# Attention's first step on plain fp32 operands, and the rotation's halves swapped by DMA, in an eight-core decoder layer

## The chip, the cores and the metric

The kernel runs on the eight cores of one Trainium2 chip. Every core runs the same program on its own data; the cores don't talk to each other. The metric is the device time of one execution in microseconds (us), as the slowest core has it. Engines are called as in the profile: PE (TensorE, with its weight loads shown as PEld), DVE (VectorE), ACT (ScalarE), POOL (GpSimd) and SP (SyncE, which here only issues DMAs).

## What is computed

One decoder layer on x of shape 4 x 256 x 256 in fp32, cut to what matters:

```
x = x + attention(layernorm(x))          # 16 query heads, 4 key/value heads, D = 128, window 128
x = x + cross(layernorm(x))              # rounded to fp8 steps, times ctx, plus bias
x = x + experts(layernorm(x))            # 32 experts, the best 4 of each token

def rotate_half(x): x1, x2 = split(x, 2, axis=-1); return concatenate([-x2, x1])
def apply_rope(u, sin, cos): return u * cos + rotate_half(u) * sin       # u = q and k

scores = einsum(q, k) / sqrt(D), masked to a band; probs = softmax(scores); out = (probs @ v) @ wo
```

Accuracy is kept by splitting: a matmul of fp32 operands is made of three on halves, high x high, high x low and low x high, where the high half is the operand rounded to the matmul's type (`F32R`) and the low half what is left.

## The kernel before

**Stages.** Each core computes attention for all four batches, which it takes in an order of its own, then the second and third stage for its 128 rows. Attention runs in 16 steps `s` (4 batches x 4 key heads). A step has its projections: the unit `("K", s, 0)` (128 x 256) and the units `("Q", s, 0)` and `("Q", s, 1)` (two heads each, 128 x 512). Per batch there are also two units X (transposes of the normalised rows) and two units V. All units pass through the two PSUM banks of `proj_ps` in turn, so that a unit waits until the one two places before it is freed (`proj_free`).

**The loop.** Work is pipelined over `turn`, with an order written out by hand for each engine. In turn t, PE computes scores of step t, values of t-2, the output projection of t-4 (`project_out`), transposes of the probabilities of t-1 and the projections K and Q of t+2. DVE takes the scores' maxima, lowers the halves and forms `row_inv` (`inverse_sums`, the reciprocal of the sums of step t); ACT does the exponentials (`exps`) and the high halves; POOL multiplies the probabilities by `row_inv` (`normalise`, in two parts) and lowers q (`query_low`). Engines take their instructions in program order.

**The rotation.** ACT copies the halves of a unit from PSUM to the other half's partitions of `swap` (lines 796 and 797). DVE multiplies the bank by the cosine into `k_rot` or `q_rot` (lines 1043 and 1046) and frees it. POOL multiplies `swap` by the signed sine (lines 1467 and 1471), and DVE adds it to `k_rot` or `q_rot` (line 1063, `rotate`).

**Weights.** The ten pieces of weights (128 x 1024 each) pass through two buffers `stage`: SP loads one when the piece two before it has been lowered, ACT writes the high half (line 776), DVE (five of them) or POOL (line 1458) the low half. `wk` and `wq0` come first, and the first step needs both halves of both. The experts' weights come in eight chunks: two are loaded at turn 9, three when all projections are done, three when the last output projection is done; each part of a chunk (gate, up, down) is split by ACT (line 894) and lowered by POOL or DVE (line 420, `low_on_dve` says which).

**Filling matmuls.** Line 617 multiplies ones by ones, to no purpose but to keep PE busy: three times at the start, twice after the first transposes and once after the first K.

## Time and profile before

| | us |
|---|---|
| median of three runs | 288.02 |
| lowest and highest | 287.23, 288.09 |
| the profiled execution | 287.1 |
| its span on the slowest core (core 1), which the page shows | 285.3 |
| spans of the eight cores | 282.8 to 285.3 |

The page gives each engine's busy time, the span in 40 slices of 7.1 us, and the groups of instructions by line. A PE that is shown busy is not at its peak, since a matmul's record covers its latency too: in the middle of the kernel records of 0.28 us start 0.12 us apart. What a stage costs is therefore read from the starts of like work in the chain of waits and in the timeline, not from busy time.

### The profile page before, as it was taken

Reading aid. Unit: us, or ns where it says so; the run is one execution under the profiler, and the core shown is the slowest. Engines: PE = TensorE matmul, PEld = TensorE weight load, DVE = VectorE, ACT = ScalarE, POOL = GpSimd, SP = SyncE. Lnnn points to the kernel's source line nnn. Section 1 sums busy time; section 2 is a strip of 40 time slices with the busy share of each in tenths; the row PEclk is TensorE's granted clock in tenths of the full one; section 3 lists DMA queues with packets and bytes.
Section 4 is the critical chain, followed back from the end, with each engine's and each line's share of the span. In section 5 each row is a group of like instructions: output and inputs, shape, how many; then the busy total and the mean of one; then the engine's idle time right before and its main releaser. Section 6 shows DMA issues by size and latency. Waiting matters only on the chain.

```text
span 285.3 us, 5689 instructions; the slowest of 8 cores (282.8 to 285.3 us)
## 1 busy us (share of the span) xinstructions
PE 263.5 (92%) x1838; PEld 240.7 (84%) x1838; DVE 242.4 (85%) x651; ACT 216.4 (76%) x558; POOL 189.9 (67%) x158
## 2 busy tenths in 40 slices
PE   5769689799999999999979999999999989999996
PEld 2558478798998999899979998999999888789895
DVE  1559969999989999799999997989998776767973
ACT  1477689999999989697869896977978879067631
POOL 0048659956799895668778674769576759319930
PEclk9597979999999999999999999999999999999999
DMA  6895312000020000000008000000068000580000
GB/s 147 285 243 164 110 39 74 2 0 3 1 77 0 0 2 1 2 1 2 0 1 314 19 3 0 3 0 0 2 209 290 1 2 0 176 319 4 1 2 20
DMA packets 4781, 17.99 MB, mean 63 GB/s; under 512 B 912, under 2 KB 1808, under 8 KB 3600
## 3 DMA queue, kind: packets, MB, share of 16 engines
q1 hardware_dynamic: 4752, 17.63, 19.6%
q8 instruction: 15, 0.25, 0.3%
q14 instruction: 14, 0.11, 0.1%
HBM read 17.50 MB, written 0.13 MB: 62 GB/s over the span
## 4 chain that ended last, share of the span: by engine, by line
PE 66%; DVE 16%; ACT 9%; issue 5%; DMA 2%; POOL 0%; DVEq 0%; ACTq 0%; POOLq 0%
PE proj_ps L484 18%; PE acc_ps L484 10%; PE o_ps L484 10%; PE score_ps L484 6%; PE pt_ps L550 5%; PE score_ps L537 3%; PE gate_ps L687 3%; PE acc L484 3%; PE up_ps L484 3%; ACT probs L837 2%; DVE q_rot L1063 2%; PE gate_ps L484 2%; DMA x_res<-x_in 2%; DVE q_rot L1046 2%; DVE low_middle L420 2%
## 5 line engine op out<-in xcount | busy, mean ns | idle before, releaser
L837 ACT ACTIVATE probs<-probs,row_max 128x128 f32<-128x128 f32 (+1 forms) x128 | 57.2, 450 | 7.7 <-DVE row_max L1082 6.9
L1498 POOL TENSOR_TENSOR probs<-probs,row_inv 128x512 f32<-128x512 f32 (+1 forms) x32 | 47.9, 1499 | 9.0 <-DVE row_inv L1105 9.0
L484 PE MATMUL proj_ps<-xnt_hi,proj_hi 128*128 128x256 f32 x160 | 49.4, 309 | 4.3 <-DVE q_rot L1046 2.3
L1471 POOL TENSOR_TENSOR swap<-swap,sin_sb 128x512 f32<-128x512 f32 x32 | 46.1, 1442 | 10.0 <-ACT swap L797 9.9
L484 PE MATMUL proj_ps<-xnt_hi,proj_lo 128*128 128x256 f32 x160 | 46.9, 293 | 0.0
L484 PE MATMUL proj_ps<-xnt_lo,proj_hi 128*128 128x256 f32 x160 | 46.8, 293 | 0.0
L1063 DVE TENSOR_TENSOR q_rot<-q_rot,swap 128x512 f32<-128x512 f32 x32 | 40.2, 1255 | 0.1
L484 PEld LDWEIGHTS proj_ps<-xnt_hi,proj_hi 128*128 128x128 f32 x160 | 32.4, 203 | 6.0 <-DVE q_rot L1046 2.7
L484 PE MATMUL acc_ps<-out_hi,o_hi 128*128 128x256 f32 x120 | 33.8, 282 | 0.0
L1467 POOL TENSOR_TENSOR swap<-swap,sin_sb 128x256 f32<-128x256 f32 x16 | 13.1, 820 | 30.7 <-ACT swap L797 30.7
L484 PE MATMUL acc_ps<-out_lo,o_hi 128*128 128x256 f32 x120 | 33.6, 280 | 0.0
L484 PE MATMUL acc_ps<-out_hi,o_lo 128*128 128x256 f32 x120 | 33.5, 279 | 0.0
L484 PEld LDWEIGHTS proj_ps<-xnt_lo,proj_hi 128*128 128x128 f32 x160 | 32.2, 201 | 0.5 <-issue 0.5
L1020 DVE TENSOR_TENSOR pt_lo<-pt_ps,pt_hi 128x512 fp32r<-128x512 f32 x48 | 32.6, 680 | 0.0
L796 ACT ACTIVATE swap<-proj_ps 64x512 f32<-64x512 f32 (+1 forms) x48 | 25.1, 524 | 9.7 <-PE proj_ps L484 8.7
L484 PEld LDWEIGHTS proj_ps<-xnt_hi,proj_lo 128*128 128x128 f32 x160 | 32.2, 201 | 0.0
L1488 POOL TENSOR_TENSOR q_lo<-q_rot,q_hi 128x256 fp32r<-128x256 f32 x32 | 26.3, 825 | 7.6 <-ACT q_hi L827 7.5
L550 PE MATMUL pt_ps<-ident,probs 128*128 128x128 f32 x192 | 28.7, 273 | 2.7 <-POOL probs L1498 1.4
L550 PEld LDWEIGHTS pt_ps<-ident,probs 128*128 128x128 f32 x192 | 23.1, 140 | 7.1 <-POOL probs L1498 1.8
L537 PE MATMUL score_ps<-k_rot,q_rot 128*128 128x128 f32 x128 | 25.0, 276 | 3.3 <-DVE row_max L1082 1.9
L849 ACT ACTIVATE pt_hi<-pt_ps 128x512 fp32r<-128x512 f32 x48 | 27.9, 586 | 0.0
L1046 DVE TENSOR_TENSOR q_rot<-proj_ps,cos_sb 128x512 f32<-128x512 f32 x32 | 21.9, 684 | 5.8 <-ACT swap L797 5.6
(250 smaller groups left out, 824.1 us busy)
## 6 DMA issues: line engine op xcount, KB each, us to landing
raw_middle<-expert_in SPq DMA_DIRECT2D x3, 1152.0 KB, 11.3
raw_end<-expert_in SPq DMA_DIRECT2D x3, 1152.0 KB, 11.6
raw_early<-expert_in SPq DMA_DIRECT2D x2, 1152.0 KB, 9.3
stage<-wq_in SPq DMA_DIRECT2D x4, 512.0 KB, 4.8
stage<-wo_in SPq DMA_DIRECT2D x4, 512.0 KB, 4.2
x_res<-x_in SPq DMA_DIRECT2D x4, 256.0 KB, 6.6
ctx_raw<-ctx_in SPq DMA_DIRECT2D x1, 1024.0 KB, 8.9
stage<-wk_in SPq DMA_DIRECT2D x1, 512.0 KB, 6.8
```

The source lines that it names most:

```text
L484: last = nc.tensor.matmul(dst, a, b_, start=start and n == 0, stop=stop and n == 2, skip_group_check=skip)
L537: nc.tensor.matmul(bank[:, 0:W], q_rot[:, 0, s % 2, h, :], k_rot[:, s % 2, 0:W], start=True, stop=True)
L550: last = nc.tensor.transpose(pt_ps[:, m % 2, h * W:(h + 1) * W], probs[:, s % 2, h, c * W:(c + 1) * W], ident[:])
L796: nc.scalar.activation(swap[0:P // 2, j, 0:n], bank[P // 2:P, 0:n], ACT.Copy)
L837: last = nc.scalar.activation(p, p, ACT.Exp, bias=row_max[:, s % 2, h, blk:blk + 1], scale=-1.0, accum_out=row_sum[:, s % 2, h, blk:blk + 1])
L849: nc.scalar.activation(pt_hi[:, c, :], pt_ps[:, m % 2, :], ACT.Copy).then_inc(pt_hi_done, 1)
L1020: return nc.vector.tensor_tensor(dst, src, hi.bitcast(F32), ALU.subtract)
L1046: nc.vector.tensor_tensor(q_rot[:, :, which % 2, 2 * t:2 * t + 2, :].rearrange("p b a n -> p a b n"), bank.rearrange("p (a b n) -> p a b n ...
L1063: nc.vector.tensor_tensor(dst, dst, add, ALU.add).then_inc(rope_done, 1)
L1471: nc.gpsimd.tensor_tensor(v, v, sin_sb[:].unsqueeze(1).to_broadcast([P, 2, T]), ALU.mult).then_inc(rope_sin, 1)
L1488: nc.gpsimd.tensor_tensor(q_lo[:, s % 2, hs, :], q_rot[:, 1, s % 2, hs, :], q_hi[:, s % 2, hs, :].bitcast(F32), ALU.subtract).then_inc(q_l ...
L1498: nc.gpsimd.tensor_tensor(p, p, inv, ALU.mult).then_inc(prob_norm, 1)
```

## The change

The first step (batch 0, `which == 0`) is projected with plain fp32 matmuls from the unsplit weights and from `xnt_plain`, a copy of the transposed rows; the halves of these rows are then made from that copy. Weights have a buffer each (`proj_raw`, `out_raw`, which share their place with the low halves), so that SP issues the first six at once. `wk` is lowered on DVE after the first K, `wq0` and `wv` on POOL. PE gets eight filling matmuls at the start, one after the transposes, none after the first K. From step 2 on (`BY_SCALAR = 2`) DVE multiplies the bank by the cosine and by the sine (into `turned`) and frees it; SP issues two DMAs that swap the halves of `turned` into `swap`; POOL subtracts `swap` from `k_rot` or `q_rot`. Context, chunks 0 and 1 and some rows are loaded later, chunks in three parts. In the last stage POOL lowers chunk 4's up part in DVE's place, and `down` does the six matmuls with `h_hi` before it waits for `h_lo`.

```diff
+BY_SCALAR = 2
-WARM_START, WARM_NORMED, WARM_KEY = 3, 2, 1
+WARM_START, WARM_NORMED = 8, 1
-    low_on_dve = {(c, DOWN) for c in range(TURN_CHUNKS, CHUNKS)} | {(4, UP)}
+    low_on_dve = {(c, DOWN) for c in range(TURN_CHUNKS, CHUNKS)}
...
+                def swap_halves(unit):
+                    kind, which, t = unit
+                    j, n = (0, T) if kind == "K" else (1 + t, 2 * T)
+                    sp.wait_ge(proj_free, freed(unit_no[unit]))
+                    sp.wait_ge(rope_done, 3 * (which - 1) + j + 1)
+                    sp.dma_start(swap[0:P // 2, j, 0:n], turned[P // 2:P, j, 0:n]).then_inc(swapped[j], 16)
+                    sp.dma_start(swap[P // 2:P, j, 0:n], turned[0:P // 2, j, 0:n]).then_inc(swapped[j], 16)
...
-                for b in range(1, B):
-                    load_x(b)
-                for name in split_order[2:4]:
-                    load_piece(name)
-                sp.dma_start(ctx_raw[:], ctx_in).then_inc(ctx_loaded, 16)
+                load_piece("wq1")
+                load_piece("wv")
+                load_x(1)
+                load_piece("wq2")
+                load_piece("wq3")
...
+                for s in range(BY_SCALAR, STEPS):
+                    for part, unit in enumerate((("K", s, 0), ("Q", s, 0), ("Q", s, 1))):
+                        swap_halves(unit)
+                        if s == 12:
+                            sp.wait_ge(ctx_rounded, 1)
+                            load_part(0, part)
+                    if s < 5:
+                        load_piece(f"wo{s - 1}")
+                    if s == 5:
+                        sp.dma_start(ctx_raw[:], ctx_in).then_inc(ctx_loaded, 16)
+                sp.wait_ge(rope_done, 3 * STEPS)
+                for c in range(1, EARLY_CHUNKS + MIDDLE_CHUNKS):
                     load_chunk(c)
...
+                        dve.wait_ge(proj_full, u + 1)
+                        dve.wait_ge(score_full, 4 * (which - 1))
+                        wait(dve, swapped[j], 32 * (which - BY_SCALAR))
+                        cosine(unit)
+                        if kind == "K":
+                            last = nc.vector.tensor_tensor(turned[:, 0, 0:T], bank[:, 0:T], sin_sb[:], ALU.mult)
+                        else:
+                            last = nc.vector.tensor_tensor(turned[:, j, :].rearrange("p (a n) -> p a n", a=2),
+                                                           bank.rearrange("p (a n) -> p a n", a=2),
+                                                           sin_sb[:].unsqueeze(1).to_broadcast([P, 2, T]), ALU.mult)
+                        last.then_inc(proj_free, 1)
...
+                    pool.wait_ge(proj_free, freed(unit_no[unit]))
+                    pool.wait_ge(swapped[j], 32 * (which - BY_SCALAR + 1))
...
+                    nc.gpsimd.tensor_tensor(dst, dst, turn_, ALU.subtract).then_inc(rope_done, 1)
```

**PE at the start.** The first rows of PE's program, from the filling matmuls to the first step's projections, before:

```order
L617 MATMUL pt_ps<-probs 128x384 x3
L498 MATMUL proj_ps<-ident,xn 128x128 x4
L617 MATMUL pt_ps<-probs 128x384 x2
L484 MATMUL proj_ps<-xnt_hi,proj_hi 128x256
L484 MATMUL proj_ps<-xnt_lo,proj_hi 128x256
```

and after:

```order
L673 MATMUL pt_ps<-probs 128x384 x8
L553 MATMUL proj_ps<-ident,xn 128x128 x4
L673 MATMUL pt_ps<-probs 128x384
L536 MATMUL proj_ps<-xnt_plain,proj_raw 128x256 x10
L518 MATMUL proj_ps<-xnt_hi,proj_hi 128x256
```

Ten plain matmuls stand where thirty on halves stood, and they read neither half of the rows nor of the weights.

**POOL in turns 0 and 1.** `probs<-probs,row_inv` are the two parts of `normalise`, `proj_lo` a piece of weights that is lowered, `q_lo` is `query_low`. Before, with the waits in brackets:

```order
L1498 TENSOR_TENSOR probs<-probs,row_inv 128x4x128 [waits recip_done]
L1458 TENSOR_TENSOR proj_lo<-stage,proj_hi 128x1024 [waits weight_hi]
L1498 TENSOR_TENSOR probs<-probs,row_inv 128x4x256 [waits recip_done]
L1471 TENSOR_TENSOR swap<-swap,sin_sb 128x512 [waits proj_act]
L1467 TENSOR_TENSOR swap<-swap,sin_sb 128x256 [waits proj_act]
L1488 TENSOR_TENSOR q_lo<-q_rot,q_hi 128x256 [waits rope_hi]
L1471 TENSOR_TENSOR swap<-swap,sin_sb 128x512 [waits proj_act]
L1498 TENSOR_TENSOR probs<-probs,row_inv 128x4x128 [waits recip_done]
L1488 TENSOR_TENSOR q_lo<-q_rot,q_hi 128x256 [waits rope_hi]
L1498 TENSOR_TENSOR probs<-probs,row_inv 128x4x256 [waits recip_done]
```

and after:

```order
L1602 TENSOR_TENSOR probs<-probs,row_inv 128x4x128 [waits recip_done]
L1542 TENSOR_TENSOR proj_lo<-proj_raw,proj_hi 128x1024 [waits piece_high5]
L1602 TENSOR_TENSOR probs<-probs,row_inv 128x4x256 [waits recip_done]
L1572 TENSOR_TENSOR k_rot<-k_rot,swap 128x256 [waits swapped0,proj_free,rope_done]
L1572 TENSOR_TENSOR q_rot<-q_rot,swap 128x2x2x128 [waits swapped1,proj_free]
L1572 TENSOR_TENSOR q_rot<-q_rot,swap 128x2x2x128 [waits swapped2,proj_free]
L1592 TENSOR_TENSOR q_lo<-q_rot,q_hi 128x256 [waits rope_hi] x2
L1602 TENSOR_TENSOR probs<-probs,row_inv 128x4x128 [waits recip_done]
L1542 TENSOR_TENSOR proj_lo<-proj_raw,proj_hi 128x1024 [waits proj_full,piece_high2]
L1602 TENSOR_TENSOR probs<-probs,row_inv 128x4x256 [waits recip_done]
```

The three multiplications by the sine have become the last step of the rotation; all three, and both `q_lo`, now stand between one step's `normalise` and the next one's, and a further piece is lowered in turn 1 (and in turn 2).

**ACT from the second exponentials of turn 1 on.** Each pair `probs,row_sum` is one head's `exps`; after:

```order
L894 ACTIVATE q_hi<-q_rot 128x256 [waits rope_done] x2
L904 ACTIVATE probs,row_sum<-probs,row_max 128x128 [waits score_max]
L904 ACTIVATE probs,row_sum<-probs,row_max 128x256
L904 ACTIVATE probs,row_sum<-probs,row_max 128x128 [waits score_max]
L904 ACTIVATE probs,row_sum<-probs,row_max 128x256
```

and the same stretch, one turn on, before:

```order
L827 ACTIVATE q_hi<-q_rot 128x256 [waits rope_done]
L796 ACTIVATE swap<-proj_ps 64x256 [waits rope_done,proj_full]
L797 ACTIVATE swap<-proj_ps 64x256
L837 ACTIVATE probs,row_sum<-probs,row_max 128x128 [waits score_max]
L837 ACTIVATE probs,row_sum<-probs,row_max 128x256
L796 ACTIVATE swap<-proj_ps 64x512 [waits rope_done,proj_full]
L797 ACTIVATE swap<-proj_ps 64x512
L837 ACTIVATE probs,row_sum<-probs,row_max 128x128 [waits score_max]
L837 ACTIVATE probs,row_sum<-probs,row_max 128x256
```

The copies into `swap` are gone, and both `q_hi` of the next step stand ahead of this step's last two exponentials.

## Rows read from the trace of the kernel before

**Rows 1.** The page: busy us, share of the span and instructions by engine.

```profile
PE 263.5 (92%) x1838; PEld 240.7 (84%) x1838; DVE 242.4 (85%) x651; ACT 216.4 (76%) x558; POOL 189.9 (67%) x158
```

**Rows 2.** Stretches: their length, busy us (instructions) of PE, PEld, DVE, ACT, POOL; granted clock, DMA share, GB/s.

```profile
0.00:41.30 41.30, 30.49 (x148) 24.91 (x148) 27.68 (x58) 23.89 (x50) 17.39 (x20) 0.83 0.60 171
41.30:86.70 45.40, 41.81 (x305) 38.19 (x306) 42.82 (x122) 43.59 (x124) 36.60 (x30) 1.00 0.09 25
```

**Rows 3.** The chain of waits (start, us, what): turn 7's start, then output projections.

```profile
112.93 0.22 PE score_ps L537 x2
...
129.19 2.83 PE acc_ps L484 x24
...
156.06 2.83 PE acc_ps L484 x24
...
195.51 2.83 PE acc_ps L484 x24
...
207.67 2.83 PE acc_ps L484 x24
```

**Rows 4.** Timeline of DVE: start, us, line, instruction, [idle before and releaser]; selected.

```profile
11.57 1.23 DVE L1020 TENSOR_TENSOR proj_lo<-stage,proj_hi 128x1024 fp32r<-128x1024 f32 x1 [0.51 <-ACT proj_hi L776]
14.85 0.43 DVE L1043 TENSOR_TENSOR k_rot<-proj_ps,cos_sb 128x256 f32<-128x256 f32 x1 [2.05 <-ACT swap L797]
...
26.84 0.68 DVE L1046 TENSOR_TENSOR q_rot<-proj_ps,cos_sb 128x512 f32<-128x512 f32 x1
...
37.56 0.41 DVE L1043 TENSOR_TENSOR k_rot<-proj_ps,cos_sb 128x256 f32<-128x256 f32 x1
37.90 0.41 DVE L1070 TENSOR_TENSOR k_lo<-k_rot,k_hi 128x256 fp32r<-128x256 f32 x1
...
41.29 0.19 DVE L1105 RECIPROCAL row_inv<-row_sum 128x8 f32<-128x8 f32 x1
```

**Rows 5.** Groups by line and shape: count, busy us, mean ns, idle before and releaser.

```profile
L1471 POOL TENSOR_TENSOR swap<-swap,sin_sb 128x512 f32<-128x512 f32 x32 | 46.1, 1442 | 10.0 <-ACT swap L797 9.9
L1063 DVE TENSOR_TENSOR q_rot<-q_rot,swap 128x512 f32<-128x512 f32 x32 | 40.2, 1255 | 0.1
L1498 POOL TENSOR_TENSOR probs<-probs,row_inv 128x1024 f32<-128x1024 f32 x16 | 31.3, 1954 | 0.0
L1488 POOL TENSOR_TENSOR q_lo<-q_rot,q_hi 128x256 fp32r<-128x256 f32 x32 | 26.3, 825 | 7.6 <-ACT q_hi L827 7.5
L1046 DVE TENSOR_TENSOR q_rot<-proj_ps,cos_sb 128x512 f32<-128x512 f32 x32 | 21.9, 684 | 5.8 <-ACT swap L797 5.6
L1063 DVE TENSOR_TENSOR k_rot<-k_rot,swap 128x256 f32<-128x256 f32 x16 | 15.0, 939 | 0.0
L827 ACT ACTIVATE q_hi<-q_rot 128x256 fp32r<-128x256 f32 x32 | 13.3, 416 | 2.5 <-DVE q_rot L1063 2.0
L1467 POOL TENSOR_TENSOR swap<-swap,sin_sb 128x256 f32<-128x256 f32 x16 | 13.1, 820 | 30.7 <-ACT swap L797 30.7
L1458 POOL TENSOR_TENSOR out_lo<-stage,out_hi 128x1024 fp32r<-128x1024 f32 x4 | 9.6, 2396 | 2.4 <-DVE proj_lo L1020 2.4
```

**Rows 6.** One line: min/median/max ns of DVE's rotation of Q.

```profile
L1063 DVE TENSOR_TENSOR q_rot<-q_rot,swap x32: 680/1143/2584, 21.5 to 215.1; 128x512 f32<-128x512 f32 x32
```

**Rows 7.** DMA issues: count, KB each, median us to landing.

```profile
stage<-wo_in SPq DMA_DIRECT2D x4, 512.0 KB, 4.2
...
out<-res SPq DMA_DIRECT2D x1, 128.0 KB, 1.7
```

**Rows 8.** Timelines (columns as in rows 4): ACT's first copies, POOL after the first reciprocal.

```profile
9.78 0.81 ACT L785 ACTIVATE xnt_hi<-proj_ps 128x256 fp32r<-128x256 f32 x2 [0.72 <-PE proj_ps L498]
...
41.56 1.04 POOL L1498 TENSOR_TENSOR probs<-probs,row_inv 128x512 f32<-128x512 f32 x1 [0.47 <-DVE row_inv L1105]
```

**Rows 9.** The chain of waits again: one head's exponentials, in turn 5.

```profile
95.68 0.99 ACT probs L837 x4
```

**Rows 10.** Timeline of PE in the last stage, at the up part of chunk 4.

```profile
266.60 0.44 PE L484 MATMUL up_ps<-high_rotated,x3t_hi 128*128 128x384 f32 x1 [0.47 <-DVE low_middle L420]
```

More of the change, by code:

```diff
@@ L32 @@
 CHUNK_W = 2 * PART + CB * C
-STAGES = 2
 EARLY_CHUNKS = 2
@@ L302, in bass_decoder_layer @@
         xn_ready = sem("xn_ready")
-        weight_hi = sem("weight_hi")
-        weight_lo = sem("weight_lo")
+        plain_ready = sem("plain_ready")
+        first_high = sem("first_high")
+        first_low = sem("first_low")
+        piece_high = [sem(f"piece_high{n}") for n in range(len(PIECES))]
+        piece_low = [sem(f"piece_low{n}") for n in range(len(PIECES))]
         proj_full = sem("proj_full")
@@ L309, in bass_decoder_layer @@
         rope_done = sem("rope_done")
+        swapped = [sem(f"swapped{j}") for j in range(3)]
         rope_hi = sem("rope_hi")
@@ L491, in proj @@
                     bank = proj_ps[:, u % 2, :]
-                    wait(pe, proj_free, u - 1)
+                    wait(pe, proj_free, freed(u - 2))
+                    if kind in "KQV" and which == 0:
+                        plain_proj(kind, t, bank)
+                        return
                     if kind == "X":
@@ L744, in down @@
                         cols = slice(i * P, (i + 1) * P)
-                        last = mm3(acc[:, 0:C], (h_hi[:, c % 2, cols], h_lo[:, c % 2, cols]), (wh[:, i, :], wl[:, i, :]),
-                                   c == 0 and i == 0, c == CHUNKS - 1 and i == CB - 1)
+                        for n, w in enumerate((wh, wl)):
+                            nc.tensor.matmul(acc[:, 0:C], h_hi[:, c % 2, cols], w[:, i, :],
+                                             start=c == 0 and i == 0 and n == 0, stop=False)
+                    pe.wait_ge(h_lo_done, c + 1)
+                    for i in range(CB):
+                        cols = slice(i * P, (i + 1) * P)
+                        last = nc.tensor.matmul(acc[:, 0:C], h_lo[:, c % 2, cols], wh[:, i, :], start=False,
+                                                stop=c == CHUNKS - 1 and i == CB - 1)
                     last.then_inc(down_done, 1)
@@ L783, in proj @@
                     act.wait_ge(proj_full, u + 1)
-                    if kind == "X":
+                    if kind == "X" and which == 0:
+                        nc.scalar.activation(xnt_plain[:, :, t * P:(t + 1) * P],
+                                             bank[:, 0:C].rearrange("p (a n) -> p a n", a=CC),
+                                             ACT.Copy).then_inc(plain_ready, 1)
+                    elif kind == "X":
                         nc.scalar.activation(xnt_hi[:, :, t * P:(t + 1) * P],
@@ L944, in _ @@
                         split_piece("wo1")
+                    if turn == 2:
+                        split_piece("wo0")
+                    if turn == 1:
+                        split_piece("wv")
                     if turn >= 1:
@@ L950, in _ @@
                         query_high(turn + 1, 0)
-                    key(turn + 2)
+                    if turn >= 1:
+                        query_high(turn + 1, 1)
                     if turn >= 1:
@@ L1022, in lower_piece, with cosine @@
                 def lower_piece(name):
-                    dve.wait_ge(weight_hi, split_no[name] + 1)
-                    lower(w_flat(name, 1), stage[:, split_no[name] % STAGES, :], w_flat(name, 0)).then_inc(weight_lo, 1)
+                    n = piece_no[name]
+                    dve.wait_ge(piece_high[n], 1)
+                    lower(w_flat(name, 1), w_raw(name), w_flat(name, 0)).then_inc(piece_low[n], 1)
+                def cosine(unit):
+                    kind, which, t = unit
+                    bank = proj_ps[:, unit_no[unit] % 2, :]
+                    if kind == "K":
+                        return nc.vector.tensor_tensor(k_rot[:, which % 2, :], bank[:, 0:T], cos_sb[:], ALU.mult)
+                    return nc.vector.tensor_tensor(
+                        q_rot[:, :, which % 2, 2 * t:2 * t + 2, :].rearrange("p b a n -> p a b n"),
+                        bank.rearrange("p (a b n) -> p a b n", a=2, b=TPB),
+                        cos_sb[:].rearrange("p (b n) -> p b n", b=TPB).unsqueeze(1).to_broadcast([P, 2, TPB, W]),
+                        ALU.mult)
                 def proj(unit):
@@ L1575, in _ @@
                         lower_piece("wo3")
+                    if turn == 2:
+                        lower_piece("wo0")
+                    if turn == 1:
+                        lower_piece("wv")
                     if turn == 4:
```

194 lines of the change are left out of this document (107 added, 87 removed).

## The prediction, made before the changed kernel was run

> **What bounds the kernel now.** I read the page's busy times first: PE is busy for 263.5 us of the 285.3, DVE for 242.4, ACT for 216.4 and POOL for 189.9 [rows 1]. That makes PE the bound on average, so the next view is by stretch [rows 2]. Late in the loop the chain of waits lies on PE alone, and two output projections of neighbouring turns start 12.16 us apart, at 195.51 and 207.67 [rows 3]: this is PE's own turn, and nothing done to ACT or DVE shortens it. Up to 41.3 us PE is busy for only 30.5, part of that filling matmuls, at a mean granted clock of 0.83; from 41.3 to 86.7 DVE and ACT are busy for 42.8 and 43.6 of 45.4 [rows 2]. So the time to be won lies ahead of about 100 us, and in the few places later where a turn is longer than PE's 12.16. The reader is to see in the timeline of DVE [rows 4] how the first turns go: DVE waits 2.05 us for the first K's copies, is then nearly without a gap, and reaches the first `row_inv` at 41.29.
>
> **The start.** Now K's matmuls wait for four things: both halves of the rows and of `wk`. With plain operands they wait for the copy of the rows alone. The first K's cosine stands at 14.85 [rows 4]. In the new order ACT's second copy of the transposed rows ends near 10.5, as now [rows 8]; two plain matmuls of 256 columns cost 0.9 us (a score's plain 128 columns take 0.22 [rows 3], so 0.44 for 256; on halves the six took about 0.7), to 11.4; DVE then lowers `wk` in 1.23 [rows 4] and reaches K's cosine near 13.0: 1.85 us earlier. From there to the cosine of the second step's Q (26.84 before) DVE loses the lowering of `wv` (1.2, now POOL's) and about 0.6 of waiting for the halves' copies, but keeps the first two steps' rotations: 14.85 to 26.84 becomes 13.0 to 23.2. The list from there to 37.56 is the same, 10.7 us, to 33.9. Then DVE has the cosine and the sine of K (2 x 0.43), `k_lo` (0.41 [rows 4]) and cosine and sine of Q (2 x 0.68 [rows 5]), 2.6 us, and no longer waits for ACT's copies: **the first `row_inv` comes at 36.5 instead of 41.29**, 4.8 earlier. The eight filling matmuls run while nothing is ready. If they last beyond 9 us, each record costs PE some 0.3 to 0.6.
>
> **The rotation.** Per step DVE loses two rotations of Q at 1.255 and one of K at 0.939, 3.45 us, and gains sine products at 0.684 twice and 0.43 once, 1.80 [rows 4, 5]: 1.65 us less in each of 14 steps. ACT loses its six copies. POOL keeps three operations of the same sizes. In a turn that PE fills these savings are worth nothing. What is new is a ring. POOL's row of work now has `normalise` of step t, in turns 0 to 5 a piece to lower, and then all three rotations of step t+2; ACT's `q_hi` waits for the last of them and stands ahead of the last two exponentials of step t+1; these make `row_inv` of t+1, which POOL's `normalise` waits for. I price one round: 0.47 from `row_inv` to POOL's start [rows 8]; 1.04 and 1.95 for the two parts [rows 5, 8]; 0.82 for K and twice 1.44 for Q, taken from the sine products of the same size [rows 5]; `q_hi` 0.42; two heads' exponentials at 0.99 [rows 9]; the reciprocal 0.19 [rows 4]; 0.1 for hand-overs. That is **9.8 us, and 12.2 with a lowered piece** at 2.40 [rows 5]. The first hides under PE's 12.16; the second governs turns 0 to 3, in which PE has no output projection yet and would be faster.
>
> The subtraction by POOL in place is in no row. The lowest bound for Q is 1.04, POOL's own multiplication of 512 elements [rows 8], the highest twice a `q_lo` of 256, 1.65 [rows 5]; I take 1.44 for the sizes. The swap by DMA isn't either: 1.7 us is what a 128 KB store took, 4.2 a 512 KB load [rows 7], and a unit of Q moves 256 KB by two DMAs; I take 2.2. Nothing can make it free, and it is covered: Q's second product is ready about 2.6 us into a turn, so that its swap is in at 4.8, and POOL gets to it no sooner than 5.
>
> So `row_inv` of step 4 comes at 36.5 + 4 x 12.2 = 85.3; lowering q of step 6, which PE needs for turn 6, is done 10.5 us later (0.47 + 1.04 + 2.40 + 1.95 + 0.82 + 2 x 1.44 + 0.82, and 0.1), at 95.8. Turn 6 is PE's own, 12.2 and 0.2 for two more transposes, and turn 7 starts at 108.2 where it starts at 112.93 now [rows 3]: **-4.7 us**. After turn 5 no piece is lowered, and PE's turn decides again.
>
> **Turns 8 and 9.** Between the output projections at 129.19 and 156.06 lie 26.9 us where two turns of PE, with one small transpose more, take 24.4 [rows 3]. In turn 8 DVE rounds the context besides its other work. With 3.3 us less to do over two turns it can make up all of the 2.4; POOL's part of this sits in the ring and its waits stay. Between 0 and 2.4 I take **-1.8**.
>
> **The last stage.** PE's recorded wait for chunk 4's up part is 0.47 us [rows 10], and a record covers some 0.16 more. Moved to POOL the part is there sooner; POOL's later parts each come one part later and still ahead of PE. `down` gains no more than 0.2 at the very end. I take **-0.6**, between -0.9 and +1.0 (should POOL fall behind). The later loading of chunks 1 to 4 I cost at nothing: it begins when POOL has done the last rotation, in turn 14, and ACT asks for chunk 1 in turn 16. The turn and a half between, over 12 us, are more than the 9.5 that 1152 KB take at the rate of a 512 KB load [rows 7]; the other three follow behind. If the cover is gone, each us of it holds up ACT in the tail of attention.
>
> **The sum.** -4.7 - 1.8 - 0.6 = -7.1. The profiled execution took 287.1, so 280.0; the median of the runs is 0.9 above the profiled one, so **280.9 us**.
>
> **A rule beside the rows.** DVE's rotation of Q, an operation with both inputs in SBUF, takes 0.680 at best and 2.584 at worst [rows 6], while its products out of PSUM keep to a mean of 0.684 [rows 5]. The Trainium skill (SBUF — State Buffer, "SBUF: two separate sides") says that DVE with two SBUF inputs and GpSimd lock one pair of ports against each other for a whole instruction; this case's spread agrees. By that rule POOL's operations go unhindered once DVE's rotations are gone; were that worth a tenth of the 3.7 us of rotations in a round, four rounds would give 1.5 us more.
>
> **The rivals.** *The ring is longer.* POOL's subtraction, with a pattern in four dimensions on both sides, or the hand-overs, cost 1.2 us more per round. Four rounds are 4.8 us: the fill gains nothing, and 285.7 remains. For it: five engines hand over in that ring. Against: every term has a row. *The fill keeps more.* At POOL's low bound the ring has 11.2 us with a piece; four rounds are 4 less, PE's own work leaves about 2.5 of that, and with all of turn 8's 2.4 the time is 277.5. *Slower: the swap's round trip governs every turn.* The maxima of a turn's first head, cosine and sine of Q, the swap, POOL's rotation, `q_hi`, two exponentials and `row_inv` follow each other, 7.1 us without the swap. From 5.1 us of swap on this exceeds 12.16; at 6.6 each of about 13 turns is 1.5 longer, 20 us in all, and the time is 300; the 7.1 won are used up at 5.7. Against it stand 1.7 and 4.2 [rows 7]; for it, that two of the ways go through 64 partitions only and that SP issues in order behind its waits. The Trainium skill (SBUF — State Buffer, "Door 1: The DMA port swizzle" and "The DMA setup-cost knee") has 64 partitions at about half the bandwidth, 218 GB/s, and some 2 us fixed: 2.6 us for 128 KB, an estimate, which no row here shows and which stays below that point. *It doesn't come through.* The first steps' gain is eaten because PE, with nothing ready, falls to the lower clock and the first turns are bound by ACT as now: 287.5.
>
> **How the numbers follow.** Chances: the forecast 0.58, the longer ring 0.18, the fuller fill 0.11, the slow swap 0.07, no effect 0.06. The range from 276 to 286 takes in the first three and leaves out the last two and the edges. A measurement of this kernel can tell about 0.3%, 0.9 us, from no change: faster 0.87, same 0.06, slower 0.07.
>
> **What would show it.** In the new trace: K's first cosine at 13, the first `row_inv` near 36.5 and the fifth near 85; rounds of 12 us up to turn 4 with POOL nearly full; swaps landing in about 2 us; turn 7's first score near 108; 12.16 between later output projections; no wait of PE for chunk 4's up part. It is wrong if POOL waits for the swaps, if `q_hi` holds up ACT by more than the ring allows in late turns, or if PE's clock stays low beyond 40 us.

## The result, and the profile after

The changed kernel takes **291.38 us** (median; 291.32 to 291.62) where the kernel before took 287.62 beside it: a ratio of 1.0129, 95% interval 1.0104 to 1.0154. It is 1.3% slower. The prediction said 280.9 against 288.02, which is 2.5% faster, with a range that ended at 286. In some executions the cores of one half of the chip show a lower granted clock and take about 3 to 10% longer; the times, ratios and means below are those of the others.

The page's busy times [rows 1] are now:

```profile
PE 265.5 (92%) x1830; PEld 240.0 (83%) x1830; DVE 216.8 (75%) x647; ACT 172.1 (59%) x475; POOL 187.7 (65%) x161
```

The work did go away as planned: DVE has 25.6 us less to do, ACT 44.3. The time didn't follow. The stretches show where it went (columns as in rows 2; the cuts are at the first, the fifth and the last `row_inv`):

```profile
0.00:39.70 39.70, 28.78 (x129) 20.95 (x130) 23.47 (x55) 20.77 (x45) 14.74 (x18) 0.96 0.52 139
39.70:91.20 51.50, 45.91 (x321) 41.27 (x320) 36.69 (x122) 32.38 (x102) 40.26 (x34) 0.97 0.38 104
91.20:229.50 138.30, 135.14 (x1022) 127.34 (x1021) 114.34 (x362) 86.97 (x278) 96.36 (x86) 0.99 0.29 73
229.50:289.70 60.20, 55.62 (x365) 50.47 (x363) 42.31 (x109) 32.00 (x53) 36.37 (x23) 1.00 0.32 104
```

The first stretch is 1.6 us shorter than before (41.3). The second, four turns, is 51.5 us where it was 45.4 [rows 2]: 6.1 are lost there, with DVE and ACT busy for 37 and 32 of it, and PE idle for 5.6 (3.6 before) at a granted clock of 0.97 (1.00 before). The clock is not the cause: two cores (2 and 6) were granted 1.00 over these four turns and took 51.4 us, the others 51.5. The third is 0.8 longer, the last 0.9 shorter. Together +4.4, the difference of the spans, 285.3 and 289.7.

What do two engines wait for that have become so idle? These are the two largest of ACT's waits (us in total, times, longest us):

```profile
ACT probs L904 <- DVE row_max L1171: 31.0, 23, 3.0
ACT k_hi L885 <- POOL k_rot L1572: 23.4, 11, 4.3
```

The second did not exist before (the first came to 6.9): ACT copies K's high half only when POOL has rotated K, and in eleven turns it stands still for that. The chain of waits shows what stands behind it, in turn 2:

```profile
63.95 0.21 DVE row_inv L1194
64.16 0.07 issue
64.23 0.48 POOL probs L1602
64.71 0.53 issue
65.23 1.53 POOL out_lo L1542
66.77 0.82 issue
67.59 1.90 POOL probs L1602
69.49 0.70 POOL k_rot L1572
70.19 0.02 issue
70.22 0.03 ACT k_hi L885
70.24 0.29 issue
70.54 0.59 ACT v_hi L856
71.13 0.02 issue
71.15 0.70 DVE v_lo L1088
71.85 0.04 issue
71.90 2.67 PE proj_ps L518 x18
```

Read it from the top: the reciprocal, POOL's first normalising part, the lowered piece, the second part, K's rotation. Only then come ACT's `k_hi` and, queued behind it, ACT's copy of the values, DVE's low half of them, and PE. In another turn the same wait holds ACT's copy of the outputs, and DVE stands still for 3.87 us behind that. Timelines of ACT and of DVE:

```profile
85.63 0.42 ACT L885 ACTIVATE k_hi<-k_rot 128x256 fp32r<-128x256 f32 x1 [4.26 <-POOL k_rot L1572]
85.95 0.58 ACT L924 ACTIVATE o_hi<-o_ps 128x512 fp32r<-128x512 f32 x1
```

```profile
86.56 0.69 DVE L1088 TENSOR_TENSOR o_lo<-o_ps,o_hi 128x512 fp32r<-128x512 f32 x1 [3.87 <-ACT o_hi L924]
```

POOL's rotations, by line and shape (min/median/max ns, first and last start), and the DMAs (KB each, median us to landing):

```profile
L1572 POOL TENSOR_TENSOR q_rot<-q_rot,swap x28: 1270/1293/1307, 45.9 to 217.8; 128x512 f32<-128x512 f32 x28
L1572 POOL TENSOR_TENSOR k_rot<-k_rot,swap x14: 724/741/920, 45.2 to 214.4; 128x256 f32<-128x256 f32 x14
```

```profile
swap<-turned SPq DMA_DIRECT2D x56, 128.0 KB, 2.3
...
proj_raw<-wq_in SPq DMA_DIRECT2D x4, 512.0 KB, 10.6
```

A rotation of Q takes 1.29 us, below the 1.44 of the prediction. A swap's transfer takes 2.3, the way from DVE's product to both halves in place some 3.1 (SP's issues and the transfer, one case in the chain of waits). The loads of `wq` take 10.6 us each (median of four) at the start, where the same loads took 4.8 before: six pieces are now asked for at once.

### The profile page after: what moved, and what is told of

Same layout as the page of the kernel before. It is cut to its first block, busy times and chain, and to the rows that moved or that the text cites. A ratio compares the mean times of both kernels' runs of the same rounds, so it can differ in the third digit from the quotient of the medians.

```text
span 289.7 us, 5690 instructions; the slowest of 8 cores (286.2 to 289.7 us)
## 1 busy us (share of the span) xinstructions
PE 265.5 (92%) x1830; PEld 240.0 (83%) x1830; DVE 216.8 (75%) x647; ACT 172.1 (59%) x475; POOL 187.7 (65%) x161
## 4 chain that ended last, share of the span: by engine, by line
PE 50%; DVE 15%; ACT 13%; issue 7%; POOL 7%; DMA 4%; SPq 2%; ACTq 0%; DVEq 0%; POOLq 0%
PE proj_ps L518 14%; PE acc_ps L518 7%; PE o_ps L518 6%; PE score_ps L518 4%; POOL probs L1602 4%; PE pt_ps L608 4%; ACT probs L904 4%; DMA proj_raw<-wq_in 3%; PE gate_ps L518 3%; PE up_ps L518 3%; PE score_ps L595 2%; ACT o_hi L924 2%; PE acc L802 2%; PE gate_ps L743 2%; ACT pt_hi L916 2%
## 5 line engine op out<-in xcount | busy, mean ns | idle before, releaser
L518 PE MATMUL proj_ps<-xnt_hi,proj_hi 128*128 128x256 f32 x150 | 44.9, 300 | 9.6 <-DVE v_lo L1088 3.5
L1572 POOL TENSOR_TENSOR q_rot<-q_rot,swap 128x512 f32<-128x512 f32 x28 | 35.9, 1290 | 16.9 <-DMA swap<-turned 16.9
L518 PE MATMUL proj_ps<-xnt_hi,proj_lo 128*128 128x256 f32 x150 | 43.4, 289 | 0.0
L518 PE MATMUL proj_ps<-xnt_lo,proj_hi 128*128 128x256 f32 x150 | 43.4, 289 | 0.0
L518 PEld LDWEIGHTS proj_ps<-xnt_hi,proj_hi 128*128 128x128 f32 x150 | 29.4, 196 | 11.9 <-DVE v_lo L1088 4.1
L1088 DVE TENSOR_TENSOR o_lo<-o_ps,o_hi 128x512 fp32r<-128x512 f32 x32 | 22.0, 686 | 22.0 <-ACT o_hi L924 21.9
L518 PE MATMUL acc_ps<-out_lo,o_hi 128*128 128x256 f32 x120 | 33.6, 280 | 0.0
L518 PE MATMUL acc_ps<-out_hi,o_lo 128*128 128x256 f32 x120 | 33.6, 280 | 0.0
L518 PEld LDWEIGHTS proj_ps<-xnt_hi,proj_lo 128*128 128x128 f32 x150 | 29.7, 198 | 0.0
L518 PEld LDWEIGHTS proj_ps<-xnt_lo,proj_hi 128*128 128x128 f32 x150 | 29.5, 197 | 0.0
L1171 DVE CUSTOM_DVE_ANT_0 probs<-score_ps,mask_sb 128x256 f32<-128x256 f32 x64 | 26.8, 418 | 0.0
L904 ACT ACTIVATION_READ_ACCUMULATOR probs<-probs,row_max 128x1 f32 x128 | 24.5, 192 | 0.0
## 6 DMA issues: line engine op xcount, KB each, us to landing
proj_raw<-wq_in SPq DMA_DIRECT2D x4, 512.0 KB, 10.6
```

Source lines behind the costliest of these rows:

```text
L518: last = nc.tensor.matmul(dst, a, b_, start=start and n == 0, stop=stop and n == 2, skip_group_check=skip)
L904: last = nc.scalar.activation(p, p, ACT.Exp, bias=row_max[:, s % 2, h, blk:blk + 1], scale=-1.0, accum_out=row_sum[:, s % 2, h, blk:blk + 1])
L1088: return nc.vector.tensor_tensor(dst, src, hi.bitcast(F32), ALU.subtract)
L1171: nc.vector.tensor_tensor_reduce(probs[:, s % 2, h, W:3 * W], bank[:, W:3 * W], mask_sb[:], -SCALE, 3e38, ALU.add, ALU.min, row_max[:, s % ...
L1572: nc.gpsimd.tensor_tensor(dst, dst, turn_, ALU.subtract).then_inc(rope_done, 1)
```

## The experiments

Fourteen kernels were run, each beside the kernel before. The time is that of the slowest of eight cores, and cores mostly differ by 2 to 5 us in one run. So the last column has the mean of all cores' spans, which is steadier; before has 283.6 to 283.9 there. For one kernel this mean still moves by 0.1 to 0.8 us (standard deviation) from run to run.

| kernel | median us | ratio to before (95%) | cores' mean span |
|---|---|---|---|
| the change | 291.38 | 1.0129 (1.0104 to 1.0154) | 287.8 |
| last stage alone | 286.07 | 0.9949 (0.9928 to 0.9970) | 282.5 |
| start and last stage, old rotation | 287.99 | 1.0006 (0.9988 to 1.0024) | 283.9 |
| the same, two pieces to DVE | 287.44 | 1.0000 (0.9976 to 1.0025) | 284.2 |
| change, no swap | 290.77 | 1.0110 (1.0083 to 1.0136) | 287.3 |
| change, pieces to DVE | 290.76 | 1.0109 (1.0071 to 1.0146) | 286.0 |
| change, ACT's `k_hi` later | 285.89 | 0.9943 (0.9919 to 0.9967) | 282.2 |
| change, K's rotation first | 283.93 | 0.9869 (0.9838 to 0.9899) | 280.6 |
| K first, no swap | 283.94 | 0.9892 (0.9864 to 0.9919) | 280.3 |
| K first, pieces to DVE | 284.2 | 0.9899 (0.9868 to 0.9931) | 280.7 |
| K first, old start | 283.49 | 0.9878 (0.9850 to 0.9905) | 279.7 |
| K first, wq1 split later | 282.99 | 0.9847 (0.9824 to 0.9870) | 279.6 |
| K first, loads paced | 286.17 | 0.9968 (0.9951 to 0.9984) | 282.4 |
| K first, both of these | 283.19 | 0.9848 (0.9819 to 0.9877) | 279.3 |
| K first, both, pieces to DVE | 283.51 | 0.9858 (0.9813 to 0.9904) | 279.5 |

Each kernel was also profiled in one execution, on all eight cores. Where a "mean of the cores" is given for a stretch below, it is from that execution.

### Which part loses: the last stage alone, and the change without its rotation

The theory at this point: the rotation part loses, by ACT's wait for K. The rival: the crowded start and the pieces on POOL do.

Last stage alone, on the kernel before:

```diff
-    low_on_dve = {(c, DOWN) for c in range(TURN_CHUNKS, CHUNKS)} | {(4, UP)}
+    low_on_dve = {(c, DOWN) for c in range(TURN_CHUNKS, CHUNKS)}
...
-                    pe.wait_ge(h_lo_done, c + 1)
+                    pe.wait_ge(h_hi_done, c + 1)
```

> The kernel before, with only the two edits of the last stage: chunk 4's up part is lowered by GpSimd, and the down products take the high halves first and wait for the low half only behind them. In the changed kernel the last stage was 0.9 us shorter than before. If that is worth of these two edits, the time is 286.7 to 287.1 (0.5 to 0.9 below before); if it comes only from the later end of attention (GpSimd and ScalarE had more time to prepare the chunks), it is within 0.3 of before.

Measured: 286.07, 1.5 us below before (0.9 to 2.1), more than either side expected. From the last reciprocal to the end it takes 59.8 us on the mean of the cores, before 61.1, and no core is more than 0.1 off. So 1.2 us of gain are in these edits and not in the later end of attention; the rest lies ahead of the first reciprocal, where the edits change nothing.

The change without its rotation (the lists of ACT, DVE and SP are put back to the old rotation's order as well):

```diff
-BY_SCALAR = 2
+BY_SCALAR = 16
...
-                    key_turned(turn + 2)
-                    query_turned(turn + 2, 0)
                     query_turned(turn + 2, 1)
+                    key_turned(turn + 3)
```

> The changed kernel with the old rotation in all 16 steps: ScalarE swaps the halves while it empties the bank, GpSimd multiplies by the sine, VectorE adds; each engine has these in the old places. The plain first step, the early weight pieces (lowered on GpSimd in turns 0 to 5) and the new order of the last stage stay. If the rotation part is the loss (the handing on from GpSimd's late subtractions to ScalarE and back), this kernel keeps the 1.5 us of the start and the 0.9 us of the last stage and comes to 285 to 287. If the crowded start and the pieces on GpSimd are the loss, the late turns need not change and it stays at 290 to 292.

Measured: 287.99, neither 285 to 287 nor 290 to 292. It lies 3.4 below the change, so most of the loss is the rotation's; but it lies 1.9 above the last stage alone, so **start and moved pieces cost something too**. Its first reciprocal is 1.2 us earlier than before, its fourth 2.8 later, on the slowest core; on the mean of the cores 1.6 earlier and 0.6 later.

### Is it the wait for K, and what makes K late

```diff
                     normalise(turn, 0)
+                    key_turned(turn + 2)
                     if turn == 5:
...
-                    key_turned(turn + 2)
                     query_turned(turn + 2, 0)
```

> The changed kernel with GpSimd's rotation of K moved from behind both normalising parts to between them, ahead of the lowered piece. In the changed kernel ScalarE waits 23.4 us in 11 places for K's rotation, with the values', outputs' and probabilities' copies behind it, and VectorE and PE behind those. If that wait is the loss, it goes, and the time falls by 2 to 4 us, to 287.5 to 289.5. If the length of the ring is what governs turns 0 to 5, moving one operation within it changes nothing but the order: 291 or, since the second normalising part comes 0.8 later, up to 293.

Measured: **283.93, 7.4 us below the change** and 1.3% below the kernel before, from moving one instruction of 0.74 us ahead, in every turn, of POOL's piece and second normalising part. The expectation of 2 to 4 us was too small. The largest of ACT's waits are now

```profile
ACT probs L904 <- DVE row_max L1171: 31.8, 26, 2.9
ACT o_hi L924 <- PE o_ps L518: 14.1, 9, 2.1
ACT q_hi L894 <- POOL q_rot L1572: 10.9, 13, 1.5
```

with none for K; ACT now waits longer for PE's `o_ps`. The stretches (cuts at the same reciprocals):

```profile
0.00:39.40 39.40, 29.84 (x129) 21.95 (x130) 23.52 (x55) 20.77 (x45) 15.12 (x18) 0.91 0.51 140
39.40:86.80 47.40, 43.67 (x315) 40.70 (x314) 38.80 (x123) 33.17 (x102) 40.82 (x34) 0.96 0.43 114
86.80:222.00 135.20, 134.32 (x1027) 127.28 (x1026) 115.78 (x362) 86.99 (x277) 96.95 (x86) 1.00 0.31 75
```

The second is 47.4 (51.5 in the change), the third 135.2 with PE busy for 134.3 of it (138.3 in the change, 137.5 before). So the wait did not cost the first turns alone: on the mean of the cores it took 4.3 us up to the fifth reciprocal and 2.7 between the seventh and the last. Here the granted clock of the second stretch is 0.96, lower than in the change, and the stretch is 4.1 shorter all the same.

The other end of the same wait, in ACT's list:

```diff
-                    if turn >= 1:
-                        key_high(turn + 1)
...
                     pt_half(turn - 1, 0)
+                    if turn >= 1:
+                        key_high(turn + 1)
```

> The changed kernel with GpSimd's order left as it is, and ScalarE's copy of K's high half moved behind o_half(turn-2,0), both value copies and pt_half(turn-1,0). The K rotation is as late as in the changed kernel. If the loss came from what stood behind ScalarE's wait (the copies that PE's next matmuls need), this gives back most of what moving K's rotation did: 284 to 286. If it came from the lateness of K's low half itself, which the scores of the next turn wait for, this gives nothing, or is worse: 290 to 292.

Measured: 285.89, as the first theory had it. K is rotated as late as in the change (5.5 us behind the reciprocal in the first turns), nothing is taken away on any engine, and 5.5 of the 7.4 us come back. So most of the loss is not that K is late. It is what stands behind the instruction that waits for it. The other 1.9 us were not taken apart; ACT still waits 8.4 us for K here, in five places.

The swap left out, so that POOL subtracts the products unswapped and the exchange of the halves is missing:

```diff
-                    sp.dma_start(swap[0:P // 2, j, 0:n], turned[P // 2:P, j, 0:n]).then_inc(swapped[j], 16)
-                    sp.dma_start(swap[P // 2:P, j, 0:n], turned[0:P // 2, j, 0:n]).then_inc(swapped[j], 16)
...
-                        dst, turn_ = k_rot[:, which % 2, :], swap[:, 0, 0:T]
+                        dst, turn_ = k_rot[:, which % 2, :], turned[:, 0, 0:T]
```

> The changed kernel without the DMA swap: GpSimd subtracts the sine products as they stand, unswapped, so this kernel leaves out the exchange of the halves; VectorE's next product waits for the subtraction instead. If the swap's way of 3.1 us (2.2 was priced) governs the turns, the time falls by several us, to 285 or below. If GpSimd's row of work (both normalising parts and a lowered piece ahead of the rotations) sets when K's rotation is done, the swaps are mostly in before GpSimd comes to them and it falls by less than 1.5 us, to 290 or 291.

Measured: 290.8, 0.6 below the change. In the change POOL waited 16.9 us for swaps in ten places; without them it waits longer for ACT's `q_hi` (16.0 in the change), and ACT still for K (its waits, then POOL's):

```profile
ACT k_hi L883 <- POOL k_rot L1569: 20.9, 10, 4.3
```

```profile
POOL q_lo L1589 <- ACT q_hi L892: 28.9, 15, 4.6
```

The pieces, from POOL to DVE, behind the reciprocals:

```diff
-                    if turn == 2:
-                        lower_piece("wo0")
...
                     inverse_sums(turn)
+                    if turn < 6:
+                        lower_piece(("wq3", "wv", "wo0", "wo1", "wo2", "wo3")[turn])
```

> The changed kernel with the six pieces of turns 0 to 5 (wq3, wv, wo0 to wo3) lowered by VectorE (1.23 us each, behind the reciprocal of the turn) and not by GpSimd (2.4 us, between the two normalising parts). The second normalising part and all three rotations of these turns come 2.4 us sooner; GpSimd's list is otherwise as in the changed kernel. If only the pieces push K's rotation behind ScalarE's wait, all of the loss is won back, 284 to 285; if the wait is there without a piece too (turns 6 to 13 lose 1.8 us further, from 3.5 to 5.3), it keeps part of it: 286 to 289.

Measured: 290.76, and 286.0 on the cores' mean. This run is not clear-cut. On the slowest core of the profiled execution the five rounds up to the sixth reciprocal take 57.9 us where the change needs 63.4, so that the pieces do lengthen the rounds; the next two take 33.6 where the change needs 28.7. There DVE waits 1.6 us for ACT's high half of the last piece, and PE 2.8 for DVE (more on this below). The cores' mean keeps 1.8 us of it, the slowest core 0.6. Both ranges expected were too low: with the pieces gone from POOL, ACT still waits for K, 11.6 us in nine places, and what the rounds gain is mostly lost again.

### What bounds the kernel with K's rotation first

Two edits that were shown above, now each on top of K's rotation first: the pieces on DVE, and no swap.

```diff
                     normalise(turn, 0)
+                    key_turned(turn + 2)
...
-                    key_turned(turn + 2)
...
+                        lower_piece(("wq3", "wv", "wo0", "wo1", "wo2", "wo3")[turn])
```

> GpSimd's rotation of K between the normalising parts, and the six pieces on VectorE as well. With K's rotation first the time was 283.9. If GpSimd's ring (12.2 us with a piece, 9.8 without) still sets the pace of turns 0 to 5, taking 2.4 us out of it brings these turns to PE's own pace and the time to 281 to 282.5. If PE or VectorE sets it by now, VectorE's 1.23 us more per turn show and the time is 284 to 285.

```diff
-                    pool.wait_ge(swapped[j], 32 * (which - BY_SCALAR + 1))
```

> GpSimd's rotation of K between the normalising parts (283.9), without the DMA swap: GpSimd subtracts the unswapped products, so this kernel leaves out the exchange of the halves. GpSimd waits 16.2 us for the swaps in 10 places in the kernel with the swap. If a swap of 3.1 us holds up the loop once K's rotation is early, the time falls by 2 us or more, to 282 or below; if GpSimd would only wait for something else instead (PE is busy for 134.3 of 135.2 us between the reciprocals of steps 4 and 14), it falls by less than 1, to 283 to 284.

Measured: 284.2 and 283.94, the numbers of the sides that had the ring and the swap no longer in the way. Swaps that cost nothing bring nothing. The run with the pieces on DVE says less than its number. There the sixth reciprocal comes at 96.6 where it came at 98.2, the seventh at 112.1 in place of 111.9: what the first turns save is gone one turn later. The chain of waits of this kernel shows what takes it:

```profile
97.38 1.06 ACT out_hi L839
...
98.47 1.27 DVE out_lo L1088
99.74 0.60 DVE o_lo L1088
100.34 2.20 DVE amax_row L1299
```

DVE waits for ACT's high half of the sixth piece, lowers it, and then comes to `amax_row`, the maximum of the context, which it takes once, in turn 6, in every version and in the kernel before. PE waits 1.6 us for DVE in this turn (0.6 without the pieces). So it is DVE's list, and not PE's own work, that takes the gain back here.

From the seventh reciprocal to the sixteenth the kernels with K's rotation first take 110.1 us on every core, whatever is done to the pieces, the loads or the start (110.4 without the swap, 112.8 in the change, 111.3 before), with PE busy for 109.9 of the 110.1 on the slowest core of K's rotation first. There PE is the bound, but for turn 8, in which DVE rounds the context and the chain of waits lies mostly on it.

### The start

The old rotation, with two pieces taken from POOL:

```diff
-                    if turn == 2:
-                        lower_piece("wo0")
-                    if turn == 1:
-                        lower_piece("wv")
```

(and the same two calls on DVE, behind the reciprocals of turns 1 and 2)

> The kernel with the plain start, the old rotation and the new last stage (288.0, cores on average 283.9), with one edit: the pieces wv and wo0 are lowered by VectorE behind the reciprocals of turns 1 and 2, not by GpSimd between the normalising parts. In that kernel the first reciprocal is 1.2 us earlier than before and the fourth 2.8 later: turns 1 and 2 are 13.3 and 14.1 us where they are 10.9 and 13.0. If GpSimd's two pieces (2.4 us each) are what eats the start's gain, the fourth reciprocal comes 1.5 to 3 us sooner and the time falls to 285 to 286.5. If the start as such has it (loads for wo0 and x in these turns, the lower clock), it stays at 287.5 to 288.5.

Measured: 287.44, nothing: on the cores' mean 284.2 against 283.9. The three rounds up to the fourth reciprocal take 37.1 us on the mean of the cores, 36.7 with the pieces on POOL and 34.5 before. So these rounds are more than 2 us longer than before, whichever engine lowers the two pieces. DVE and ACT were busy nearly throughout there already [rows 2], and in both kernels ACT has to make the high halves of both pieces there too; that this is why is a reading which no run tests.

The old start, with K's rotation first (which also puts `wq0`, `wq1` and `wv` back to DVE and `wo0` back to POOL ahead of turn 0, and the filling matmuls back to three, two and one):

```diff
-                    if kind in "KQV" and which == 0:
-                        plain_proj(kind, t, bank)
-                        return
```

> The changed kernel with K's rotation between GpSimd's normalising parts (283.9) and the start of the kernel before: the first step's projections on halves, wq0, wq1 and wv lowered by VectorE ahead of the first turn and wo0 by GpSimd there, three filling matmuls; the loads are asked for in the changed kernel's order (wo0 ahead of wq3). The rotation and the last stage are the changed ones. With the plain start the first reciprocal came at 39.4 where it was 41.3 before. If the plain start is worth what that shows, this kernel takes 285.5 to 286.5. If it only puts the work off (wv and wo0 come back in turns 1 and 2, as with the old rotation, where it cost 1.4 us), this kernel takes 283.5 to 284.5 or less.

Measured: 283.49, on the cores' mean 0.9 below the plain start. **The plain first step, with the work that it puts off, is worth nothing here.** The first reciprocal comes at 39.8 with it gone and at 39.4 with it (38.8 and 38.7 on the mean of the cores), so that 1.5 of the 1.9 us are there without it. What brings those (loads that no longer wait for staging, or the third step's rotation gone from the prologue) was not taken apart.

The loads and ACT's order, together and apart:

```diff
-                split_piece("wq1")
                 query(0, 0)
                 query(0, 1)
+                split_piece("wq1")
```

```diff
                     sp.dma_start(dst[:], src).then_inc(tables_loaded, 16)
+                sp.wait_ge(plain_ready, 1)
                 load_piece("wq1")
```

> GpSimd's rotation of K between the normalising parts, and a start less crowded: wq1 and what is loaded behind it are asked for only once the first transposed rows are copied, and ScalarE splits wq1 behind the first step's copies of Q, not ahead of them. If the start lost 3 us to loads that crowd each other and to ScalarE's wait for wq1, 1.5 to 3 us of it come back: 281 to 282.5. If those waits are hidden, or the later loads (x of batch 1, wq2, wq3) now come late, it stays within 1 us of 283.9.

> K's rotation between the normalising parts, and of the start only ScalarE's order: it splits wq1 behind the first step's copies of Q and not ahead of them; all loads are queued at once as in the changed kernel. With this and the paced loads together 283.2 (cores on average 279.3, against 280.5 without either). If ScalarE's wait for wq1 (2.8 us, with Q's copies behind it) is what the start lost, this alone gives 283.0 to 283.4; if it is the crowding of the loads, it gives nothing: 283.7 to 284.2.

> K's rotation between the normalising parts, and of the start only the paced loads: wq1 and what is behind it are asked for once the first transposed rows are copied; ScalarE still splits wq1 ahead of Q's copies. If crowding is what the start lost, 283.0 to 283.4; if ScalarE's order is, wq1 comes later still and Q's copies wait longer for it: 284 to 285.5.

Measured: 283.19 together; ACT's order alone 282.99, what was expected if ACT's wait is the loss; the paced loads alone 286.17, slower than either side had it. ACT's order is worth 0.9 us on the cores' mean (279.6 against 280.6), not much more than the means move. In the profiled executions it shows as a first reciprocal at 37.0 where it was 38.7 on the mean of the cores, and nothing of that is lost later: the way from there to the seventh is 72.2 in both. Pacing alone costs 1.8: ACT, with `wq1` still ahead of Q's copies, now waits for it longer (timeline of ACT in the kernel with paced loads; in the change it was 2.81 us, to 15.73):

```profile
17.00 1.06 ACT L840 ACTIVATE proj_hi<-proj_raw 128x1024 fp32r<-128x1024 f32 x1 [4.21 <-DMA proj_raw<-wq_in]
18.09 0.59 ACT L864 ACTIVATE swap<-proj_ps 64x512 f32<-64x512 f32 x1
```

Whether pacing helps at all behind the better order isn't settled: 279.3 against 279.6.

> All three edits: K's rotation between GpSimd's normalising parts, the start less crowded, and the six pieces of turns 0 to 5 on VectorE. With the first alone 283.9, with the first two 283.2, with the first and third 284.2. If PE's own work sets the time from the fourth turn on, the shorter first turns are given back later, and it is 283 to 284; if the pieces' place had been worth something only behind an earlier start, it is 281 to 282.5.

Measured: 283.51 (ratio 0.9858), as "given back later" had it, and again with DVE's wait for ACT's high half and PE's 1.6 us for DVE in turn 6. The versions at 0.9847 to 0.9878 can't be told apart. One of them, K's rotation first with `wq1` split later, is 1.5% faster than the kernel before and 2.8% faster than the change (0.9847 / 1.0129).

## Why the prediction was wrong, step by step

- **The ring of a round** is the step that failed first. The prediction priced it through Q: `q_hi` waits for the last of three rotations, two exponentials follow. It named K's rotation only as 0.82 us in that sum. K leaves the ring earlier: `k_hi` stands near the head of ACT's turn, ahead of `v_hi`, `o_hi` and `pt_hi`, and POOL gets to K only behind both normalising parts and a piece. The rounds up to the fifth reciprocal were to be 12.2 us each, 48.8; they took 51.5. The moved wait was to be followed to what is queued behind it, and was, for `q_hi` alone. With K first they take 47.4, below the 48.8: the terms were about right (Q's rotation 1.29 for 1.44, K's 0.74 for 0.82), the path was not.
- **Turn 7 at 108.2.** This step failed too, even where the ring is mended. With K first the fifth reciprocal comes at 86.8, 1.5 later than forecast (the first is 1.9 earlier than before, the four rounds together 2.0 longer). From there to turn 7's first scores 10.5 and 12.4 us were forecast, 22.9 in all; it takes 26.1, to 112.93, just as before. The prediction had turn 6 start as soon as q's low half is there, though turn 5 starts only at the fifth reciprocal and is 12.2 long for PE itself. And it called turn 6 "PE's own". The chain of waits has DVE there, with K first:

```profile
98.60 0.69 DVE o_lo L1088
99.30 2.20 DVE amax_row L1299
...
103.78 0.60 DVE q_rot L1101
104.38 0.61 DVE turned L1123
104.99 0.04 issue
105.04 0.44 PE proj_ps L553 x2
```

  and in the kernel before:

```profile
100.21 2.20 DVE amax_row L1210
...
104.38 0.61 DVE q_rot L1046
104.99 0.04 issue
105.03 0.44 PE proj_ps L498 x2
```

  DVE reaches the context's maximum 0.9 us earlier than before, but it frees Q's bank only behind the product by the sine, 0.61 us which the old rotation did not have at this place; PE, whose next unit needs that bank, starts when it did before. The prediction counted the sine as work of DVE, not as time until the bank is free. No run moves the maximum or that product elsewhere, so what they cost is open.
- **The start**: 4.8 us to the first `row_inv` were forecast, 1.6 came (2.3 on the mean of the cores). K's cosine was to move from 14.85 to 13.0 and came at 14.54, waiting for the mask; Q's at 18.05, behind ACT's wait for `wq1` (timeline of DVE):

```profile
14.54 0.42 DVE L1100 TENSOR_TENSOR k_rot<-proj_ps,cos_sb 128x256 f32<-128x256 f32 x1 [1.08 <-DMA mask_sb<-mask_in]
18.05 0.69 DVE L1101 TENSOR_TENSOR q_rot<-proj_ps,cos_sb 128x512 f32<-128x512 f32 x1 [3.08 <-ACT swap L864]
```

  The prediction moved DVE's and PE's work and took the loads and ACT's order as they were. And it booked the piece `wv` as saved on DVE without booking it, or `wo0`, in turns 1 and 2, beyond POOL's 2.4 a round.
- **Turns 8 and 9**: -1.8. In the change half of it, 0.9: in PE's timeline the output projections of turns 8 and 10 start at 133.48 and 159.34, before at 129.02 and 155.81. With K first the output projections of turns 8 and 10 start 25.0 us apart in the chain (129.12 and 154.14) where 26.9 lay between them [rows 3]: -1.9. The term was right, and the wait for K covered half of it.
- **The last stage**: -0.6 forecast; the kernel that has these edits alone gains 1.2 in the stage itself and 1.5 in time (interval 0.9 to 2.1), the change 0.9 in the stage. Sign and place right, mis-sized. Which of the two edits brings more was not tried; the down products that start on the high half had been put at 0.2.
- **The swap**: 2.2 us priced, 3.1 measured over its whole way, and covered, as forecast. Leaving it out changes 0.6 us in the change and nothing with K first. The transfer itself takes a median of 2.3 us for 128 KB and 2.0 for 64 KB. The Trainium skill (SBUF — State Buffer, "The DMA setup-cost knee") has some 2 us fixed for every transfer, the larger part of the prediction's estimate of 2.6 for 128 KB. Here 64 KB more take 0.3 us longer, which leaves some 1.7 fixed; the trace is 0.3 below the estimate.
- **The rivals.** "The ring is longer" had the right place, 1.2 us a round and 285.7; it took the ring to be the same path. The rival that ended slower had the swap as its mechanism, and that was not it. (The fuller fill adds up to 277.8 by its own terms, not 277.5.) None of the four named ACT's wait for K, and the 0.07 given to "slower" was far too little: the sum rested on a ring of five engines of which one path had been walked.
- **The rule on ports.** With DVE's rotations gone from under POOL, POOL's operations were to go unhindered, at up to a tenth of 3.7 us a round. In the change POOL's second normalising part has a mean of 1.90 us (1.95 before [rows 5]) and `q_lo` 0.80 (0.82 [rows 5]): 0.1 us a round. And DVE's side of the contention is still there: with K first `k_lo` takes a median of 959 ns (410 at best, 2177 at worst), in the change 416, and each one above 0.42 us overlaps an operation of POOL. The Trainium skill (SBUF — State Buffer, "SBUF: two separate sides") names two SBUF inputs on DVE, which `k_lo` has; the trace agrees. No run shows what it costs the kernel.

## What to carry to other kernels

When an operation is handed to an engine with a list of its own, look at each engine that will wait for its result, and at what stands behind that wait in its list: the price is paid there, and a late result costs nothing to a queue in which nothing urgent follows. A ring over several engines has as many paths as there are results that leave it; price each, not only the last. A piece of work put off from the start is saved only if the turn that gets it has room. An earlier start that puts nothing off was kept here to the end, while shorter rounds were lost again in the one turn in which an engine has extra work. So walk the chain of waits through that turn before a gain ahead of it is booked. And count an added operation twice: as work of its engine, and as delay of whatever it stands ahead of, here the release of a bank.

## What was not expected of the hardware

The 512 KB loads of `wq` took 10.6 us (median of four) with six pieces asked for at once, and 4.8 before; those of `wo`, spread out, took 4.2 before [rows 7] and 5.0 in the change; the mask, among the first loads, landed only in time for a cosine at 14.54. SP's issue of the load of `sin_sb` took 2.75 us in the change, at 3.33, and 0.51 before, at 3.04; the five issues ahead of it in the change took 0.38 to 0.72. Why that one takes so long was not tried.
